# Writing out the loops over rounds and over layers in a six-layer local transformer

### What is the reference?

```python
def attn_layer(x, Wqkv, qs, ksc, Wo):              # 16 heads of 64, windows of 32 tokens
    q, k, v = heads(split(x @ Wqkv, 3))
    q, k = rotary(l2norm(q) * qs), rotary(l2norm(k) * ksc)
    return merge(local_attention(q, k, v)) @ Wo    # own window and the one before

def ffn_layer(x, g, bln, W1, b1, W2, b2):          # 128 -> 2 x 341 -> 128
    a, gate = split(layernorm(x, g, bln) @ W1 + b1, 2)
    return a * gelu(gate) @ W2 + b2

for i in range(6):
    x = attn_layer(shift_tokens(x), Wqkv[i], q_scale[i], k_scale[i], Wo[i]) + x
    x = ffn_layer(shift_tokens(x), ln_g[i], ln_b[i], W1[i], b1[i], W2[i], b2[i]) + x
```

### What does the change do?

Three loop statements become Python loops, so that every turn is emitted as instructions of its own: the loop over rounds and the loop over pairs of layers that PE, DVE, ACT and POOL share, and the loop over pairs of layers on the DMA queue's engine (`sp`). No instruction that computes or moves data is added, taken away or put in another order within its engine. Counts and weight addresses that were worked out from loop registers become constants. Loops in the other three blocks stay.

```diff
 def layer(p, lp, last):
     rounds(p, lp, 0, 4)
-    with engine.Fori(2, IT - 1) as pr:
+    for pr in range(2, IT - 1):
         stages((0, At(p, lp, pr)), (1, At(p, lp, pr - 1)), (0, At(p, lp, pr - 1)), (1, At(p, lp, pr - 2)))
         stages((1, At(p, lp, pr)), (0, At(p, lp, pr)), (1, At(p, lp, pr - 1)), (0, At(p, lp, pr - 1)))
     if prepare and not last:
         prepare(1 - p, lp + p)
...
 layer(0, 0, False)
-with engine.Fori(0, DEPTH // 2 - 1) as lp:
+for lp in range(DEPTH // 2 - 1):
     layer(1, lp, False)
     layer(0, lp + 1, False)
...
 layer_and_next_weights(0, 0, False)
-with sp.Fori(0, DEPTH // 2 - 1) as lp:
+for lp in range(DEPTH // 2 - 1):
     layer_and_next_weights(1, lp, True)
     layer_and_next_weights(0, lp + 1, True)
```

### What does the profiler show before the change?

The page is one execution under the profiler, slowest core; times in us unless marked ns, Lnnn a source line. Parts: engine busy times, 40 slices in busy tenths (PEclk is TensorE's granted clock), DMA queues, the critical chain, the costliest instruction groups (busy, mean ns, idle before and its releaser), DMA issues.

```text
span 2534.9 us, 87242 instructions
## 1 busy us (share of the span) xinstructions
PE 2419.4 (95%) x33218; PEld 1724.4 (68%) x33218; DVE 1886.0 (74%) x4712; ACT 1788.7 (71%) x3891; POOL 1685.1 (66%) x2109
## 2 busy tenths in 40 slices
PE   8899999999999999999999999998999998999898
PEld 6646666566656656666656666665898877999667
DVE  6778888788878877888888888886556876655564
ACT  5678888788878877888888888887453376332465
POOL 5678888888888878888888888886431165000572
PEclk9999999999999999999999999999899998999899
DMA  2111111221112111211112111111002000000022
GB/s 73 58 36 45 35 33 32 58 53 38 34 51 52 43 33 41 52 49 38 36 52 52 40 34 53 32 34 29 5 4 89 0 6 5 1 0 1 15 79 84
DMA packets 87072, 95.45 MB, mean 38 GB/s; under 512 B 43529, under 2 KB 49364, under 8 KB 86228
## 3 DMA queue, kind: packets, MB, share of 16 engines
q1 hardware_dynamic: 86868, 92.73, 13.8%
HBM read 38.16 MB, written 1.05 MB: 15 GB/s over the span
## 4 chain that ended last, share of the span: by engine, by line
PE 80%; POOL 6%; issue 5%; ACT 4%; DVE 4%; DMA 1%; SPq 1%; DVEq 0%; POOLq 0%; ACTq 0%
PE ps L867 12%; PE ps L839 12%; PE ps L922 7%; PE ps L856 6%; PE ps L894 5%; PE ps L940 4%; PE ps L908 3%; PE ps L1058 3%; PE ps L1042 3%; PE ps L1043 3%; PE ps L954 2%; PE ps L784 2%; ACT area L1230 1%; PE ps L794 1%; POOL area L1725 1%
## 5 line engine op out<-in xcount | busy, mean ns | idle before, releaser
L1230 ACT ACTIVATE area<-ps 64x128 f32<-64x128 f32 (+5 forms) x1520 | 774.0, 534 | 257.6 <-PE ps L829 64.7
L1725 POOL TENSOR_TENSOR area<-area 128x512 f32<-128x512 f32 x384 | 485.8, 1275 | 127.3 <-DVE area L2230 119.4
L1740 POOL TENSOR_TENSOR area<-area,rnq 128x512 f32<-128x512 f32 x384 | 397.2, 1045 | 23.4 <-ACT rnq L1389 18.7
L839 PE MATMUL ps<-lw,area 128*128 128x512 f32 x768 | 376.1, 611 | 8.5 <-DVE area L2230 6.9
L867 PE MATMUL ps<-lw,area 128*64 128x512 f32 x1536 | 373.6, 607 | 0.1
L2228 DVE TENSOR_TENSOR area<-ps,table 128x512 f32<-128x512 f32 x384 | 261.6, 681 | 14.8 <-ACT area L1353 14.8
L2210 DVE TENSOR_REDUCE ssq<-area 128x8 f32<-128x512 f32 x384 | 259.8, 677 | 2.2 <-ACT area L1353 2.1
L2230 DVE TENSOR_TENSOR area<-ps,table 128x512 f32<-128x512 f32 x384 | 260.3, 678 | 0.0
L856 PE MATMUL ps<-ident,area 128*128 128x128 f32 x1536 | 238.3, 278 | 5.1 <-POOL area L1740 4.8
L1353 ACT ACTIVATE area<-ps 128x512 f32<-128x512 f32 x384 | 216.7, 590 | 30.3 <-PE ps L839 30.2
L856 PEld LDWEIGHTS ps<-ident,area 128*128 128x128 f32 x1536 | 178.0, 142 | 78.7 <-issue 56.8
(11 more groups left out here) (294 smaller groups left out, 5094.9 us busy)
## 6 DMA issues: line engine op xcount, KB each, us to landing
area<-area SPq DMA_DIRECT2D x768, 64.0 KB, 2.0
lw<-in_wqk SPq DMA_DIRECT2D x24, 256.0 KB
area<-in_moe_w SPq DMA_DIRECT2D x24, 256.0 KB, 2.7
moe_gu<-in_wvT SPq DMA_DIRECT2D x12, 256.0 KB, 2.8
moe_gu<-in_wout SPq DMA_DIRECT2D x12, 256.0 KB, 3.0
area<-area SPq DMA_DIRECT2D x96, 31.8 KB
ctxT<-in_ctxT SPq DMA_DIRECT2D x64, 38.5 KB, 1.8
lw<-in_moe_w SPq DMA_DIRECT2D x8, 256.0 KB, 2.8
```

Source lines behind the costliest of these rows:

```text
L839: nc.tensor.matmul(banks[:, lb_qk[j], :], xsT[s], wqk[w.p][:, j * 512:(j + 1) * 512], start=True, stop=True).then_inc(l_qk_ps, 1)
L1230: return nc.scalar.activation(dst, src, ACT.Identity if kw else ACT.Copy, **kw)
L1725: pool.tensor_tensor(QR[s][:, cols], QR[s][:, cols], RA[s][:, cols], ALU.add).then_inc(l_rsum, 1)
L1740: pool.tensor_tensor(rows, rows, rnq[s][:, 8 * j:8 * j + 8, None].to_broadcast([S, 8, LD]), ALU.mult).then_inc(l_qkn, 1)
```

### How fast was the old version?

| what | value |
|---|---|
| median of 3 runs | 2529.68 us |
| the profiled execution | 2536.67 us, span 2534.9 us, 87242 instructions |
| TensorE matmul (PE) busy | 2419.4 us, 95% of the span, 33218 instructions |
| VectorE (DVE), ScalarE (ACT), GpSimd (POOL) busy | 1886.0 (74%), 1788.7 (71%), 1685.1 us (66%) |
| chain that ended last | PE 80%, POOL 6%, issue 5%, ACT 4%, DVE 4% |
| instruction queues, q8 and q14 | 128 packets with 2.10 MB, 76 packets with 0.62 MB |

### Faster or slower?

The edit saved 0.69% of the run time.

The kernel after takes 2516.6 us (median of 6 runs, 2510.34 to 2519.15) against 2531.47 us before (median of 6, 2526.97 to 2539.63). The ratio of the runs is 0.9931, 95% interval 0.9915 to 0.9947: faster by 17.5 us, between 13.4 and 21.5 (the two medians lie 14.9 us apart).

The account below looks back on a forecast made before the run. TensorE was taken to bound the local transformer. Removing the outer turn (7.0 us) and inner turns (3.3 to 4.5 us) saves about 11 us from 2529.7, giving 2518 us, 8 times in 10 between 2509 and 2527.

Parts of the forecast that it names:

- The mechanism: In the local transformer TensorE sets the time, busy 65.85 of 66.20 us; only what keeps it from issuing counts.
- the two terms of the forecast: Loop turns removed from TensorE's path: 7.0 us at the outer loop, 3.3 to 4.5 us at the inner loops.
- The outer turn: The outer loop's one turn, around 941 us: twelve matmuls recur after 23.53 us instead of 16.50, costing about 7.0 us.
- The inner loops: Inner loop turning 4 times in each of 6 layers: removing its turns saves 3.3 to 4.5 us.
- The lower figure: Inner loops by pitch: four looped rounds 66.20 us against 65.98, so 0.11 us a turn, 3.3 us over 30 turns.
- The upper figure: Inner loops by TensorE's issue waits before a round's first transpose: 24 of 0.19 us each, 4.5 us in sum.
- the round held up by transfers: The round after a layer's fourth, delayed by transfers, was claimed to stay as it was.
- other engines' loops: Loops on engines other than TensorE cost nothing unless their pause outlasts slack of some ten microseconds each.
- Instruction supply: Written-out rounds' code brought in anew: 0.8 us stall in each of 30 pairs gives 2543 us; slower by over 0.3%: 0.06.

### Why was the prediction right, and which of its terms were off?

The forecast was 2518 us in a range of 2509 to 2527, a saving of about 11 us from 2529.68; the kernel took 2516.6 us, a saving of 17.5 us (13.4 to 21.5) by the ratio of the runs. The mechanism was right. That the time itself came within 1.4 us is partly luck: the two terms of the forecast gave 13.5 us and not 11, rounds that it left as they were gave 2.8 us more, and the kernel before took 2531.47 us in six runs, 1.8 us more than in the three from which the forecast started.

**The main cause is the turns of the loops, above all TensorE's own.** The transformer, from its first to its last round, fell from 1606.3 to 1590.3 us. Of that, the single turn of the loop over pairs of layers gave 7.2 us (two rounds from 41.11 to 33.90 us) and the loops over rounds, with 24 turns in all, gave 6.3 us (their rounds from 997.6 to 991.3 us in all six layers). With both loops written out on TensorE alone, the kernel already gained 11.4 us (7.1 to 15.7); with them written out on all engines but TensorE, both kinds of turn cost what they had cost (pairs of rounds 33.11 us instead of 33.13, the two rounds at the outer turn 41.52 instead of 41.11). The run times alone don't split the two loops: with the loop over layers alone written out they show 15.2 us (9.6 to 20.8), with those over rounds alone 8.4 (4.3 to 12.4), together more than with both. The split rests on the starts of the rounds, in one trace of each kernel.

**The outer turn was sized rightly, 7.0 forecast and 7.2 measured.** The forecast took it from the pitch of one matmul group across the turn, 23.53 us instead of 16.50. That included what idle time alone would have missed: TensorE stood still for 3.93 us, and then the granted clock was 0.50 for 6 us, so that six matmuls took 1.30 us instead of 0.67. The Trainium skill, "Runtime: NRT & Kernel Launch", section "Instruction fetch mechanics", says that a taken branch whose target isn't in the window of code that the engine holds must wait for a fetch. The runs fit this: with two passes of the body of two layers written out, the larger instruction queue moved 125 packets, where it moved 128 with the loop, so at the turn the body had been brought in anew; and that turn held up TensorE for 3.7 to 3.9 us, VectorE for 2.9 and ScalarE for 2.5.

**The inner loops were sized too low, 3.3 to 4.5 us against 6.3.** This is the term that was mis-sized. The lower figure compared looped rounds with two written-out rounds of 16.50 us at the start of a layer, but the looped rounds themselves, once written out, take 16.44 us on average (half of a pair's 32.89); against these, two turns cost 66.20 - 4 x 16.44 = 0.44 us, 0.22 each and not 0.11. It was also taken 30 times where there are 24 turns. The upper figure, 24 pauses of TensorE of 0.19 us each, comes out: with the inner loops alone written out, their rounds fell by 4.4 us. The other 1.9 us came only once the loop over layers was written out too, and for them the forecast had no term. Nearly all of them lie in layers 1 to 4, where semaphore counts were still worked out from the outer loop's register (the median pair of rounds there took 32.96 us, against 32.86 in the layers without that register and 32.87 after the whole change). The plainest reading is that these counts cost about 0.1 us a pair; no run made the counts constant and kept the loops, so that isn't shown.

The records show why a turn on TensorE costs so much less here than at the outer loop: written out on TensorE alone, the kernel brought in 1.55 MB more instructions, about 65 KB for each of the 24 turns, so the inner body had been kept on the engine. The same section gives TensorE's instruction memory as 128 KiB, in which such a body fits; a note there speaks of only two lines of 16 KiB, in which it would not fit, and the measured bytes decide.

**That the round held up by transfers would stay was wrong in part.** The round in which the DMA queue waits for the layer before fell from 79.7 to 76.9 us over four layers. With the loop on the DMA queue's engine written out alone, these rounds took 74.4 us; in the four traces with that loop they took 77.6 to 79.7 us, in the four without it 74.4 to 76.9. Its transfers start 0.22 us earlier in each, 0.9 us in all; the remainder is the issue time of four moves, 2.4 to 4.3 us, which differs between layers of one run, and what sets it stays open.

**That other engines' loops cost nothing unless their pause outlasts their slack was right in kind, but the slack was read too large.** The forecast counted some ten microseconds to spare, over four rounds. With TensorE alone written out, VectorE's pause of 2.94 us at the outer turn still made TensorE wait for 1.9 us, and the turn cost 3.5 of 7.2 us, because the pause fell right before a result that TensorE's next transpose needs. With TensorE and VectorE written out, 1.5 us were left, behind ScalarE. In the loops over rounds the other engines' turns matter little: with all of them written out and TensorE's kept, the pairs stayed at 33.11 us; with TensorE's alone written out they took 32.95, where the whole change gave 32.89.

**Instruction supply, the feared way to a slower kernel, did not come true.** The change brings in 4.37 MB of instructions instead of 2.72, and TensorE is busy for 66.00 of 66.00 us in four written-out rounds.

The terms add up to 7.2 + 6.3 + 2.8 = 16.3 us, where the transformer's rounds show 16.0; what is left goes the other way, mostly in the second round of the first layer, 17.31 us before and 18.57 after, which was not followed up.

### What carries over to other kernels?

Price a loop by its turns, and one by one: compare the pitch of the same instruction across the turn with a pitch of the same kind of round without one, since the idle time that the profile names leaves out what the clock and the other engines add. Here a body that TensorE kept turned for some 0.2 us; one that was brought in anew cost 3.7 to 3.9 us of idle time on TensorE, and 7 us with the clock. Write such a loop out on every engine near the path, because the engine that pauses next takes over part of the cost.

### What did the runs show of the hardware?

- A body of about 65 KB on TensorE was kept across the turns of a loop (0.18 us a turn on TensorE alone, 0.24 with all that the change took away), while a body of two layers was brought in anew (the larger instruction queue, which brings TensorE's instructions, moved 125 packets with the two passes written out and 128 with the loop).
- After an idle time of 3.93 us the granted clock stood at 0.50 (1.2 GHz) for the next 6 us; the idle time itself was a little over half of the 7.2 us.
- Pauses at a turn don't add up across engines: TensorE's alone cost 7.6 us (two rounds of 41.52 us), VectorE's with ScalarE's and GpSimd's 3.5, all together 7.2.
